# Weighted target one-hots made by compare-and-multiply instead of a broadcast product

**Profile.** The page is one execution under the profiler, slowest core; times in us unless marked ns, Lnnn a source line. Parts: engine busy times, 40 slices in busy tenths (PEclk is TensorE's granted clock), DMA queues, the critical chain, the costliest instruction groups (busy, mean ns, idle before and its releaser), DMA issues. The chain is left out here.

```text
span 4353.4 us, 81263 instructions
## 1 busy us (share of the span) xinstructions
PE 3216.1 (74%) x22050; PEld 2502.4 (57%) x22054; DVE 3049.6 (70%) x10649; ACT 1215.1 (28%) x2458; POOL 2542.6 (58%) x2323
## 2 busy tenths in 40 slices
PE   3554544445268888897977889899999698968785
PEld 2222222222147777775436667777777598958775
DVE  9988888888455555566436677888888522289996
ACT  0000000000001111111320123455677300268888
POOL 1577777777446777774017777777775000038876
PEclk9756555555589999999989899999999799989998
DMA  2000000000162333333552234456666377744432
GB/s 81 3 3 3 3 3 3 3 3 3 45 68 70 71 70 71 71 73 48 244 247 69 76 103 127 137 162 172 177 192 183 111 253 241 232 153 146 160 118 68
DMA packets 469405, 442.68 MB, mean 102 GB/s; under 512 B 161584, under 2 KB 425864, under 8 KB 465027
## 3 DMA queue, kind: packets, MB, share of 16 engines
q1 hardware_dynamic: 401027, 347.27, 26.5%
q0 software_dynamic: 68096, 91.43, 9.6%
HBM read 268.13 MB, written 170.34 MB: 101 GB/s over the span
## 5 line engine op out<-in xcount | busy, mean ns | idle before, releaser
L1153 POOL DMA_INDIRECT p_rows<-nodes,index x784 | 814.9, 1039 | 512.3 <-DMA p_releases<-releases 238.1
L395 POOL DMA_INDIRECT records<-stage,pos x784 | 783.1, 999 | 359.5 <-issue 237.8
L1250 PE MATMUL p_banks<-p_one_src,p_weighted_dst 128*128 128x256 f32 x2240 | 734.6, 422 | 0.0
L503 PE MATMUL rank_ps<-oh_cell,rest 128*128 128x328 bf16 x784 | 353.5, 452 | 499.9 <-DVE lin L438 498.5
L847 POOL DMA_INDIRECT p_fetched<-nodes,p_index x560 | 560.8, 1001 | 228.8 <-issue 186.7
L889 DVE TENSOR_SCALAR p_one_dst<-iota_f,p_stage 128x128 f32<-128x128 f32 x1120 | 300.7, 359 | 294.4 <-PE p_sums L964 294.4
L1855 POOL TENSOR_TENSOR hT<-hT,gat_cnt 128x1024 f32<-128x1024 f32 (+2 forms) x88 | 185.8, 2126 | 543.2 <-DVE hT L1750 543.1
L503 PEld LDWEIGHTS rank_ps<-oh_cell,rest 128*128 128x128 bf16 x784 | 104.6, 133 | 640.1 <-issue 571.0
L1177 DVE TENSOR_SCALAR p_one_dst<-iota_f,p_stage 128x128 f32<-128x128 f32 x1120 | 268.9, 284 | 253.7 <-POOLq L1159 98.7
L957 PE MATMUL p_r_ps<-parts,p_oh_src 128*128 x3360 | 409.7, 229 | 38.0 <-issue 19.7
L1255 PEld LDWEIGHTS p_banks<-p_rows,p_weighted_dst 128*128 128x128 f32 x2240 | 342.6, 198 | 128.7 <-issue 102.2
(11 more groups left out here) (354 smaller groups left out, 5602.5 us busy)
## 6 DMA issues: line engine op xcount, KB each, us to landing
nodes<-rt_y SPq DMA_DIRECT2D x25, 2048.0 KB, 6.3
counts<-p_cell SPq DMA_DIRECT2D x325, 128.0 KB
raw<-p_cell SPq DMA_DIRECT2D x325, 128.0 KB
l_adj<-raw SPq DMA_DIRECT2D x13, 3200.0 KB, 12.3
gcn_cnt<-counts SPq DMA_DIRECT2D x12, 3200.0 KB, 11.9
gat_cnt<-counts SPq DMA_DIRECT2D x25, 1280.0 KB, 5.9
pen<-p_pen SPq DMA_DIRECT2D x325, 64.0 KB
p_srcs<-src_rows SPq DMA_DIRECT2D x140, 128.0 KB, 3.1
```

Of the source, the lines that this page charges most:

```text
L395: nc.gpsimd.indirect_dma_start(D["records"][:, :], bass.IndirectOffsetOnAxis(ap=pos[b][:, k:k + 1], axis=0), stage[:, b, k, 0:NR], None).t ...
L503: nc.tensor.matmul(acc[k][:, :], M["rest"][0:P, 0:P], oh[:, (q - 1) % NG, k, :], start=False, stop=True, skip_group_check=True)
L1153: nc.gpsimd.indirect_dma_start(rows[:, k % RING, :], None, D["nodes1"][:, :], bass.IndirectOffsetOnAxis(ap=M["index"][:, k:k + 1], axis=0) ...
L1250: nc.tensor.matmul(banks[:, bass.ds(slots[k] + (SUMS + W), W)], weighted[:, j, k, 0, :], os[:, j, k, :], start=False, stop=True, skip_grou ...
```

**Starting point.**

| what | value |
|---|---|
| median of 3 runs | 4348.09 us |
| the profiled execution: time, and its span | 4355.1 us, 4353.4 us |
| TensorE busy, matmul | 3216.1 us (74%) |
| VectorE busy | 3049.6 us (70%) |
| GpSimd busy | 2542.6 us (58%) |
| ScalarE busy | 1215.1 us (28%) |
| mean granted TensorE clock | 0.848 |

**Reference program.**

```python
def _L1_gnn_ref(h, src, dst, etype, norm, weight, w_comp, loop_weight, h_bias):
    W_rel = jnp.einsum('rb,bdf->rdf', w_comp, weight)
    seg = etype * n_nodes + dst
    agg = jax.ops.segment_sum(h[src] * norm, seg, num_segments=n_rels * n_nodes)
    agg = agg.reshape(n_rels, n_nodes, d_in)
    node_repr = jnp.einsum('rnd,rdf->nf', agg, W_rel)
    node_repr = node_repr + h_bias + h @ loop_weight
    return jax.nn.relu(node_repr)
...
    # layer 2: segment sum of the raw edge weight times a row
    msgs = edge_val[:, None] * h[edge_dst]
    out = jax.ops.segment_sum(msgs, edge_src, num_segments=N_NODES)
```

**Patch.** The two plain target one-hots are now bf16, made from the bf16 index row. The product of the pair's two target one-hots with their two weights, one two-input operation of 128x512, becomes four operations of 128x128, each of which compares the index row with the target and multiplies by the weight. The semaphore between the plain one-hots and the product is gone. TensorE reads the bf16 one-hots as they lie, where it read the upper halves of f32 before.

```diff
-        od, os = sb("one_dst", [P, 4, 2, P], F32), sb("one_src", [P, 4, 2, W], F32)
+        od, os = sb("one_dst", [P, 4, 2, P], BF16), sb("one_src", [P, 4, 2, W], F32)
...
-            def one_hots(b, j, pairs):
-                f = lambda k, n: stage[:, b, 2 * j + k, n:n + 1]
+            def one_hots(b, j):
                 for k in range(2):
-                    ins = nc.vector.tensor_scalar(od[:, j, k, :], M["iota_f"][:, 0:P], f(k, D_LOC), None, ALU.is_equal)
-                ins.then_inc(dst_made, 1)
-                for k in range(2):
-                    nc.vector.tensor_scalar(os[:, j, k, :], M["iota_f"][:, :], f(k, S_LOC), None, ALU.is_equal)
-                v.wait_ge(dst_made, pairs + 1)
-                both = stage[:, b, 2 * j:2 * j + 2, W_RAW:W_REL + 1]
-                nc.vector.tensor_tensor(weighted[:, j, :, :, :], bcast(od[:, j, :, :].unsqueeze(2), [P, 2, 2, P]),
-                                        bcast(both.unsqueeze(3), [P, 2, 2, P]), ALU.mult).then_inc(oh_ready, 1)
+                    f = lambda n: stage[:, b, 2 * j + k, n:n + 1]
+                    nc.vector.tensor_scalar(od[:, j, k, :], M["iota_w"][:, 0:P], f(D_LOC), None, ALU.is_equal)
+                    nc.vector.tensor_scalar(os[:, j, k, :], M["iota_f"][:, :], f(S_LOC), None, ALU.is_equal)
+                    for n in range(2):
+                        ins = nc.vector.tensor_scalar(weighted[:, j, k, n, :], M["iota_f"][:, 0:P], f(D_LOC), f(W_RAW + n),
+                                                      ALU.is_equal, ALU.mult)
+                ins.then_inc(oh_ready, 1)
...
                                 nc.tensor.matmul(banks[:, bass.ds(slots[k] + (SUMS + half * P), P)],
-                                                 short(os[:, j, k, half * P:half * P + P]), short(od[:, j, k, :]),
+                                                 short(os[:, j, k, half * P:half * P + P]), od[:, j, k, :],
                                                  start=False, stop=True, skip_group_check=True)
```

More of the change, by code:

```diff
@@ L1080, in pass_one @@
             s(n) for n in ("tables_in", "loop_in", "ends_ready", "stage_ready", "oh_ready"))
-        rows_ready, dst_made = s("rows_ready"), s("dst_made")
+        rows_ready = s("rows_ready")
         built, summed, cells_out, slot_free, windows_out = (
@@ L1196, in body @@
                         v.wait_ge(summed, i * (NB * G) + (b * G + 2 * j - 6 + LEAD))
-                        one_hots(b, j, i * (NB * PAIRS) + (b * PAIRS + j))
+                        one_hots(b, j)
                         if j == 0 and not (last and b == NB - 1):
```

**After the run.** Change in run time: +0.54%.

The changed kernel takes 4371.32 us (median of 5 runs, 4368.45 to 4381.24) against 4348.09 us: 1.0054 times the time of before, 95% interval 1.0039 to 1.0069. That is slower by 23 us, a small difference but beyond the uncertainty, where 125 us were forecast and 52 was the least that the range allowed.

A forecast was written before the change was run, and what follows sets the result against it. VectorE was taken as nearly the limit in the second pass: +0.37 us a pair, at most +207 us for 560 pairs, less some 80 us absorbed in waits, leaves +125 us, so 4473 us, range 4400 to 4545.

The forecast's parts named there:

- the direction: Whole kernel: slower by over 0.3%, chance 0.89; within 0.3%, 0.04; faster by over 0.3%, 0.07.
- the work of one pair: VectorE, second pass: four compare-and-multiplies 1.04 us for a 0.60 product, bf16 targets save 0.07; net +0.37 us a pair.
- third step: Second pass: of at most +207 us, some 80 absorbed by waits, +125 left; nothing else shrinks by that much.
- The share that falls into waits: VectorE's waits for gathered rows, TensorE and ScalarE absorb 0.14 to 0.15 us a pair, some 80 us, mostly early.
- nothing else in the pass shrinks by that much: Second pass: no other saving of that size; TensorE's work is the same, one operand packed more densely.
- the idle time called issue: VectorE, 2600 to 3000 us: about 0.09 us a pair of the 0.38 idle, left out of the idle that absorbs work.
- the way to the other side: GpSimd gathers in the second pass shorten without the two-input product; pass ends some 40 us sooner, 4310 us; faster: 0.07.

**Why the prediction was wrong.**

The prediction got the direction and the work of one pair right. It forecast 4473 us, 4400 to 4545; 4371.32 us was measured. It failed in its third step, what of VectorE's added work reaches the end and what else changes.

The work of a pair was forecast at plus 0.37 us: four compare-and-multiplies of 0.26 us in place of a product of 0.60, less 0.07 for the short type. The traces show 1.52 us before and 1.88 after, plus 0.36. This step held, and so did its size, up to 207 us.

The share that falls into waits was put at 80 of the 207 us, most of it early in the pass, which left 125. This came out near its size as long as a wait of VectorE on its own work stands in each pair: the changed kernel with such a wait put back took 102 us more than the kernel before, so that about 100 of its 202 us did not arrive, shorter gathers included. It held early in the pass above all: with that wait the first 40 of the 140 batches took 378 us and before 379. The kernel before with two more compares in each pair, 218 us in all, took 182 us more (4528.87 us), but there the gathers grew to 1204 ns on average, so that run does not measure the share by itself.

The step that failed is the sentence that nothing else in the pass shrinks by that much, with the idle time called issue, 0.09 us a pair, kept as it was. Two things shrank.

The larger one, and the main cause that so little of the cost arrived: the change deletes the semaphore wait between the plain targets and the product. In the kernel before, VectorE stood still ahead of each batch of four pairs, for 0.77 us where nothing else held it (median 0.97); at that place its program takes the next batch's turn numbers from a table. With the wait gone this happens ahead of 23 batches of 139 in place of all: idle time by issue went from 46.1 to 2.1 us, and a batch of four pairs from 7.14 to 7.74 us, where four pairs alone would have added 1.44. With such a wait put back into the changed kernel it took 4448.85 us, plus 102 us over its kernel before; the same kernel in the same order without the wait took 4366.20 us, plus 15. The wait is worth 87 us. The profile before had shown the gap (0.77 us, ended by issue). Its total of 46.1 us hid its size: only 47 of the 139 gaps are named issue, and the others, some no longer than 0.79 us, are put down to another engine.

The smaller one was in the prediction as the way to the other side, gathers that a two-input product stretches, at 40 us and with a chance of 0.07 of deciding the sign. It exists: gathers that met a product took 1.22 us before, and 1.61 us in the kernel with the added compares, in place of 0.95, and with the change the mean gather went from 1039 to 982 ns, 45 us of GpSimd's time. Against the kernel with the added compares, the one with four compare-and-multiplies and a wait of the same kind took 80 us less. Of that, 17 us are VectorE's work, some 34 us shorter gaps between batches, and some 30 us shorter waits for gathers. How much of this is in the 23 us of the change can't be read from it, as the stretch depends on how gathers and pairs fall together. In the changed kernel the first 40 batches, where the gathers set the pace, took 5 us less than before (374 and 379), and the other 99 took 33 us more.

So of the 102 us between forecast and measurement, 87 are the wait that the change removes. The rest is 23 us, by which the kernel with the wait put back stayed below the 125 forecast, less 8 us for the order within the pair, which lie within the uncertainty. The kernel is slower, and by 23 us only, because about 200 us of new work on VectorE added some 100 at the end, and the removed wait took 87 of them off again. The short type is within all of this: without it the changed kernel takes 27 us more (50 us over the kernel before).

Of the gap itself, that it goes with the wait is shown. It is not any wait that does it: the changed kernel keeps the waits for free banks, rows and TensorE, and one for VectorE's own copy of a batch ago. Why a wait for the engine's own work of the same pair brings the gap, whether it delays the loads of the turn numbers at all, and if so whether because the sequencer may not run ahead or because the wait's value is kept in a register, stays open; no run separates these.

The Trainium skill, page "SBUF — State Buffer", section "Who interferes with whom", says that a VectorE instruction with two inputs in SBUF contends with a GpSimd instruction that reads SBUF, that the shared ports are an exclusive lock, and that the order of issue decides who blocks. The traces agree on the contention: a gather took 1.22 or 1.61 us beside a two-input product, 0.95 without. By the starts in the trace the order does not decide: the gather of 1.61 us began 0.09 us ahead of the product, and one that began 0.02 us behind another product took 0.95; when each was issued the trace does not show. The same section says that one-input operations in a two-port mode contend too. The runs bear that out only weakly: with the plain targets back in f32 the mean gather went from 982 to 1006 ns, and with no two-input operation at all it never exceeded that.

**What to carry to other kernels.**

Look at a change for the semaphore waits that it removes, not only for the operations: a wait on the engine's own result of the same pair cost 87 us here, in gaps of mostly 0.77 us or more, one ahead of each batch, where the next loop values are loaded (that the loads are the reason is not shown). The size of such a gap is read from the timeline where the engine runs unhindered, times the number of batches (here 0.77 times 140, 108 us as an estimate, for the 87 measured), since the sum of idle time by issue, 46.1 us, leaves out the gaps that are put down to another engine. Where GpSimd issues gathers beside VectorE, price a two-input operation by the gathers as well: one two-input operation a chunk (0.82 us of VectorE in place of 0.94) gave a second pass no shorter than that of the changed kernel (1183.2 and 1184.8 us), as the first 40 batches, held by the gathers, took 32 us more and the others 32 us less.

**What the runs showed of the hardware that was not expected.**

A gather on GpSimd can lock in step with VectorE: with a pair of 1.91 us, a gather of 1.61 us and its gap of 0.30 add up to the same period, so that it met the next two-input product at the same place. This was in the kernel before with two more compares in each pair; 260 of its 784 gathers took over 1.3 us, and the mean over the pass was 1204 ns. With pairs of 1.52 us, in the kernel before, the stretched ones took 1.22 us, which with the gap of 0.30 is again the pair, and the mean was 1039.

Which of the two is held does not follow from which starts first in the trace. In the run with the added compares a gather that began 0.09 us ahead of a product was stretched to 1.61 us. One that began 0.02 us after the product (2842.12 and 2842.10) took its usual 0.95 us, and the product took 0.74 us in place of 0.68; the 48 gathers there that began within 0.025 us of a product have these two as their medians:

```profile
2842.10 0.74 DVE L1186 TENSOR_TENSOR p_weighted_dst<-p_one_dst,p_stage 128x512 f32<-128x512 f32 x1
```

```profile
2842.12 0.95 POOL L1154 DMA_INDIRECT p_rows<-nodes,index  x1 [0.30 <-issue]
```

A compare with a second per-partition operand (compare, then multiply) of 128x128 f32 takes 0.26 us from start to start (two in 0.51 us, 2846.71 to 2847.22 after the change), a plain one 0.195 (two in 0.39 us, 3152.22 to 3152.61 before): the second operation is not free at this size.
